# Two-stage window attention on eight cores: statistics of the own half from the resident tiles, of the other half on ScalarE

**Profile.** One profiled execution on the slowest core, in us unless ns is written; L12 is line 12 of the kernel. 1 busy time (PEld: TensorE's weight loads), 2 busy tenths in 40 slices (PEclk: granted clock), 3 DMA queues, 4 the chain that ended last, 5 costly groups with the idle time before them and its releaser, 6 DMA issues.

```text
span 642.6 us, 25016 instructions; the slowest of 8 cores (626.0 to 642.6 us)
## 1 busy us (share of the span) xinstructions
PE 441.9 (69%) x10476; PEld 356.8 (56%) x10476; DVE 492.3 (77%) x862; ACT 276.2 (43%) x514; POOL 315.0 (49%) x618
## 2 busy tenths in 40 slices
PE   0000000000468998998999999989999999989994
PEld 0000000000256886876888878878788877768874
DVE  2679987778736886885888888878888878848764
ACT  0000000000037664664666656656666566546651
POOL 6000000000277775765676776766767767655610
PEclk9999999999969999997999999999999999979996
DMA  8999999999107787886798887797777979786664
GB/s 241 324 348 343 334 342 341 345 338 339 50 1 160 197 199 183 214 207 162 189 219 217 213 221 193 205 224 182 208 211 201 227 195 212 169 205 154 174 160 138
DMA packets 81875, 141.04 MB, mean 219 GB/s; under 512 B 9570, under 2 KB 58980, under 8 KB 75620
## 3 DMA queue, kind: packets, MB, share of 16 engines
q1 hardware_dynamic: 80640, 138.45, 77.6%
q10 hardware_dynamic: 1124, 1.01, 0.6%
HBM read 76.50 MB, written 25.17 MB: 158 GB/s over the span
## 4 chain that ended last, share of the span: by engine, by line
PE 66%; DMA 18%; DVE 9%; issue 3%; POOL 1%; ACT 1%; SPq 1%; DVEq 0%; POOLq 0%
PE ps L565 62%; DMA stat_x<-stat_source 18%; DVE stats L387 5%; PE ps L670 4%; DVE part L391 1%; DVE folded_v L421 1%; SPq L200 1%; DVE x_buf L463 1%; ACT folded_v L531 1%; ACT folded_k L520 0%; POOL z_b L269 0%; DVE pl L457 0%; POOL pooled_b L269 0%; POOL z_a L269 0%; POOL pooled_a L269 0%
## 5 line engine op out<-in xcount | busy, mean ns | idle before, releaser
L520 ACT ACTIVATE folded_k<-ps 128x1536 f32<-128x1536 f32 x64 | 92.9, 1452 | 135.9 <-PE ps L565 135.9
L387 DVE BATCH_NORM_STATS2 stats<-stat_x 128x6 f32<-128x512 f32 x192 | 117.3, 676 | 33.8 <-DMA stat_x<-stat_source 33.6
L421 DVE TENSOR_TENSOR folded_v<-ps,folded_v 128x768 f16<-128x768 f32 (+1 forms) x128 | 91.0, 752 | 26.1 <-ACT folded_v L531 26.1
L507 ACT ACTIVATE kh_a<-pooled_a 128x128 f16<-128x128 f32 x64 | 19.9, 311 | 172.7 <-POOL pooled_b L269 172.7
L565 PE MATMUL ps<-ph,vw 96*128 96x64 f16 (+1 forms) x2048 | 90.5, 198 | 2.8 <-DVE pl L457 1.7
L531 ACT ACTIVATE folded_v<-ps 128x768 f16<-128x768 f32 (+1 forms) x128 | 76.3, 648 | 32.6 <-PE ps L565 32.6
L565 PEld LDWEIGHTS ps<-ph,vw 96*128 96x128 f16 (+1 forms) x2048 | 75.8, 106 | 25.0 <-issue 23.0
L565 PE MATMUL ps<-pl,vw 96*128 96x64 f16 (+1 forms) x1024 | 84.7, 196 | 0.0
L565 PE MATMUL ps<-part,same_group 128*128 128x1 f32 x2 | 0.6, 362 | 119.9 <-DVE part L391 119.9
L269 POOL TENSOR_SCALAR pooled_a<-pooled,rstd,shift 128x128 f32<-128x128 f32 x64 | 29.0, 453 | 107.1 <-DVE pooled L433 107.1
L313 POOL TENSOR_TENSOR rstd<-spread,power 128x2 f32<-128x2 f32 x1 | 0.7, 720 | 155.8 <-DVE spread L403 155.8
(11 more groups left out here) (104 smaller groups left out, 1110.6 us busy)
## 6 DMA issues: line engine op xcount, KB each, us to landing
stat_x<-stat_source SPq DMA_DIRECT2D x48, 1024.0 KB, 22.0
vw<-folded_v SPq DMA_DIRECT2D x384, 96.0 KB, 3.6
x_buf<-x SPq DMA_DIRECT2D x64, 384.0 KB, 6.1
y<-x_buf SPq DMA_DIRECT2D x64, 384.0 KB, 4.3
wkv<-Wkv ACTq DMA_DIRECT2D x1, 384.0 KB, 13.0
wq<-Wqt ACTq DMA_DIRECT2D x1, 256.0 KB, 16.5
wo<-Wo ACTq DMA_DIRECT2D x1, 192.0 KB, 8.1
out_bias<-out_bias_hl ACTq DMA_DIRECT2D x8, 0.4 KB, 6.5
```

The lines of the kernel that those rows point to most:

```text
L387: last = nc.vector.bn_stats(stats[:, i * (CHUNK // BN) + b, :], stat_x[k][:, BN * b:BN * b + BN])
L421: nc.vector.tensor_tensor(t[:, heads, 1], view, t[:, heads, 0], ALU.subtract).then_inc(v_fv, 1)
L507: nc.scalar.activation(kh_a[k][:], pooled_a[k][:], ACT.Copy)
L520: nc.scalar.activation(folded_k[n % 2][:].rearrange("p h s (w n) -> p (h s) w n", n=NK), acc(P_X, HEADS * PX).rearrange("p (s n w) -> p s ...
```

**Old kernel.**

| what | value |
|---|---|
| median of 3 runs | 643.16 us (638.02 to 649.9) |
| profiled execution, its own time | 644.49 us |
| span of its slowest core (of all cores) | 642.6 us (626.0 to 642.6) |
| busy: PE, PEld | 441.9 us (69%), 356.8 us (56%) |
| busy: DVE, ACT, POOL | 492.3 us (77%), 276.2 us (43%), 315.0 us (49%) |
| moved by DMA; HBM read, written | 141.04 MB; 76.50 MB, 25.17 MB |
| DVE aggregate of all statistics (part<-stats) | 162.26 us, lasting 5.36 us |
| DVE second maximum (pooled<-pool_half), mean of one | 513 ns, 64 times |
| first attention product on PE | 180.71 us |

**Reference program.**

```python
def _gn(v, G=32, eps=1e-5):          # v: (4, 256, 256, 192)
    g = v.reshape(B_, H_, W_, G, C_ // G)
    m = jnp.mean(g, axis=(1, 2, 4), keepdims=True)
    s = jnp.var(g, axis=(1, 2, 4), keepdims=True)
    return ((g - m) / jnp.sqrt(s + eps)).reshape(v.shape)

# _L0_conv_ref on _gn(x): windows of 8 x 8, shifted by 4, 6 heads of 32
xd = xw.reshape(b, nh, nw, DP, DR, DP, DR, c).max(axis=(4, 6))   # 2 x 2 maxima: 16 keys a window
q = (xq @ Wq + bq); k = (xd @ Wk + bk); v = (xd @ Wv + bv)
attn = jnp.where(mask, -jnp.inf, q * scale @ k.T + bias)
out = softmax(attn) @ v @ Wo + bo
x = x + out                                                      # float32 throughout
```

**Change tried.** The first stage now reads the own half as the 64 tiles of the second stage, in the order 10 to 63 and then 0 to 9, into the same 10 slots; tiles 0 to 9 stay there for the second stage. On each tile VectorE runs bn_stats (256 and 512 columns) and the two maxima of the keys, whose results are kept for all 64 steps; for the last six tiles the maxima come after the shift is known. The other half comes as 64 tiles of the same size into 5 buffers, and ScalarE sums each about a pivot (the mean of the first tile), once plain and once squared, with accum_out. GpSimd builds three combining matrices in place of one; TensorE makes the pivot from the first of them before the streams of ScalarE and VectorE begin, and pools the three parts at the end. The second stage has no maxima, and loads only tiles 10 to 63 again.

```diff
-STAT_COLS = H * W * GC // QUARTERS
-BN = 512
-CHUNK = 4 * BN
-CHUNKS = STAT_COLS // CHUNK
-STAT_BUFS = 8
+OTHERS = STEPS
+OTHER_BUFS = 5
+VALUES = H * W * GC
 WARM = 14
 ZS = 4
 AHEAD = 6
 SLOTS = 10
+OWN = [*range(SLOTS, STEPS), *range(SLOTS)]
+LATE = 8
+EARLY = STEPS - LATE
+LATE_POOLS = 6
+def others_before(place):
+    return min(OTHERS, place * OTHERS // (STEPS - SLOTS) + 1)
+def first_loads(slot):
+    return len(range(slot, STEPS, SLOTS))
...
-            for i in range(CHUNKS):
-                k = i % STAT_BUFS
-                if i >= STAT_BUFS:
-                    sp.wait_ge(v_stat[k], i // STAT_BUFS)
-                sp.dma_start(stat_x[k][:], stat_source[i]).then_inc(s_stat[k], 16)
-                if i == CHUNKS - STAT_BUFS:
-                    load(0)
-            for n in range(1, AHEAD):
-                load(n)
+            def load_other(i):
+                k = i % OTHER_BUFS
+                if i >= OTHER_BUFS:
+                    sp.wait_ge(a_other[k], i // OTHER_BUFS)
+                sp.dma_start(other_x[k][:], others[i]).then_inc(s_other[k], 16)
+            def load_own(place):
+                n = OWN[place]
+                k = n % SLOTS
+                if n >= 2 * SLOTS:
+                    sp.wait_ge(v_bn, 2 * (place - SLOTS) + 2)
+                elif n < SLOTS:
+                    sp.wait_ge(v_bn, 2 * OWN.index(n + SLOTS * (first_loads(k) - 1)) + 2)
+                sp.dma_start(x_buf[k][:], x[n]).then_inc(s_x[k], 16)
+            done = 0
+            for place in range(STEPS):
+                for i in range(done, others_before(place)):
+                    load_other(i)
+                done = others_before(place)
+                load_own(place)
...
-                if inside(j + AHEAD):
+                if SLOTS <= j + AHEAD < STEPS:
                     load(j + AHEAD)
...
-            done(nc.gpsimd.memset(channel_group[:], 1.0 / QUARTERS))
-            view = channel_group[:, 0:C].rearrange("p (g c) -> p g c", c=GC)
-            select(view, [[-QUARTERS, GROUPS], [0, GC]], 0, 1, ALU.is_ge, 0.0)
-            select(view, [[QUARTERS, GROUPS], [0, GC]], QUARTERS - 1, -1, ALU.is_ge, 0.0)
-            done(nc.gpsimd.tensor_copy(channel_group[:, C:CW], channel_group[:, CA:C]))
+            for t, rows, width, base in ((from_other, slice(0, 128), QUARTERS, 0), (from_a, slice(0, 128), GC, 0),
+                                         (from_b, slice(0, CB), GC, CA)):
+                done(nc.gpsimd.memset(t[:], 1.0))
+                view = t[rows, 0:C].rearrange("p (g c) -> p g c", c=GC)
+                select(view, [[-width, GROUPS], [0, GC]], base, 1, ALU.is_ge, 0.0)
+                select(view, [[width, GROUPS], [0, GC]], width - 1 - base, -1, ALU.is_ge, 0.0)
+                done(nc.gpsimd.tensor_copy(t[rows, C:CW], t[rows, CA:C]))
+            done(nc.gpsimd.tensor_copy(from_b[CB:128], from_b[0:CB]))
+            for t, weight in ((from_other, 1.0 / VALUES), (from_a, 0.5 / GC), (from_b, 0.25 / GC)):
+                done(nc.gpsimd.tensor_scalar(t[:], t[:], weight, None, ALU.mult))
...
-                pool.wait_ge(v_pool, n + 1)
+                pool.wait_ge(v_pool, OWN.index(n) + 1)
...
-            for i in range(CHUNKS):
-                if i == STAT_BUFS:
+            def halve(place):
+                n = OWN[place]
+                if place >= 2:
+                    dve.wait_ge(v_pool, place - 1)
+                view = x_buf[n % SLOTS][:].rearrange("p (w m n) -> p w m n", m=4, n=NK)
+                nc.vector.tensor_tensor(pool_half[place % 2][:], view[:, :, 0:2], view[:, :, 2:4],
+                                        ALU.max).then_inc(v_half, 1)
+            def quarter(place):
+                half = pool_half[place % 2]
+                dve.wait_ge(v_half, place + 1)
+                nc.vector.tensor_tensor(pooled[OWN[place]][:].rearrange("p n w -> p w n"), half[:, :, 0], half[:, :, 1],
+                                        ALU.max).then_inc(v_pool, 1)
+            def record(place):
+                n = OWN[place]
+                for s, cols in ((1, slice(0, TB)), (0, slice(TB, TX))):
+                    if place < EARLY:
+                        to = early[s][:, place]
+                    else:
+                        to = late[s][:, 3 + 6 * (place - EARLY):9 + 6 * (place - EARLY)]
+                    last = nc.vector.bn_stats(to, x_buf[n % SLOTS][:, cols]).then_inc(v_bn, 1)
+                return last
+            dve.wait_ge(s_other[0], 16)
+            for at, size in ((0, TOK), (TOK, TB)):
+                nc.vector.bn_stats(first_stats[:, at // TOK * 6:at // TOK * 6 + 6],
+                                   other_x[0][:, at:at + size]).then_inc(v_first, 1)
+            dve.wait_ge(v_first, 2)
+            nc.vector.bn_aggr(first[:], first_stats[:]).then_inc(v_first, 1)
+            dve.wait_ge(p_pivot, 1)
+            nc.vector.tensor_scalar(minus_pivot[:], acc(P_N, 1), -1.0, None, ALU.mult).then_inc(v_pivot, 1)
+            nc.vector.tensor_scalar(pivot[:], acc(P_N + 1, 2), VALUES / QUARTERS, None, ALU.mult).then_inc(v_pivot, 1)
+            counts = (TOK * EARLY, TB * EARLY)
+            for place in range(STEPS):
+                n = OWN[place]
+                if place == SLOTS:
                     constants()
-                k = i % STAT_BUFS
-                dve.wait_ge(s_stat[k], 16 * (i // STAT_BUFS + 1))
-                for b in range(CHUNK // BN):
-                    last = nc.vector.bn_stats(stats[:, i * (CHUNK // BN) + b, :], stat_x[k][:, BN * b:BN * b + BN])
-                last.then_inc(v_stat[k], 1)
-            for k in range(STAT_BUFS):
-                dve.wait_ge(v_stat[k], CHUNKS // STAT_BUFS)
-            nc.vector.bn_aggr(part[:], stats[:].rearrange("p r s -> p (r s)")).then_inc(v_part, 1)
-            dve.wait_ge(v_part, 1)
-            dve.wait_ge(p_mean, 1)
-            nc.vector.tensor_copy(moments[:, 0:1], acc(P_N, 1)).then_inc(v_chain, 1)
-            dve.wait_ge(v_chain, 1)
-            nc.vector.tensor_tensor(deviation[:], part[:, 0:1], moments[:, 0:1], ALU.subtract).then_inc(v_chain, 1)
+                    for s in range(2):
+                        nc.vector.memset(late[s][:, 0:1], counts[s]).then_inc(v_early, 1)
+                dve.wait_ge(s_x[n % SLOTS], 16 * (n // SLOTS if n >= SLOTS else first_loads(n % SLOTS)))
+                if place < STEPS - LATE_POOLS:
+                    halve(place)
+                record(place)
+                if place < STEPS - LATE_POOLS:
+                    quarter(place)
+                if place == EARLY:
+                    dve.wait_ge(v_bn, 2 * EARLY)
+                    for s in range(2):
+                        nc.vector.bn_aggr(late[s][:, 1:3], early[s][:].rearrange("p r s -> p (r s)")).then_inc(v_early, 1)
+                if place == EARLY + 1:
+                    dve.wait_ge(v_early, 4)
+                    for s in range(2):
+                        nc.vector.tensor_scalar(late[s][:, 2:3], late[s][:, 2:3], counts[s], None,
+                                                ALU.mult).then_inc(v_early, 1)
+                if place == STEPS - 3:
+                    for k in range(OTHER_BUFS):
+                        dve.wait_ge(a_other[k], len(range(k, OTHERS, OTHER_BUFS)))
+                    nc.vector.tensor_reduce(moments[:, 2], sums[:], AX.X, ALU.add).then_inc(v_other, 1)
+            dve.wait_ge(v_early, 6)
+            dve.wait_ge(v_bn, 2 * STEPS)
+            for s in range(2):
+                nc.vector.bn_aggr(aggregate[:, s], late[s][:]).then_inc(v_chain, 1)
             dve.wait_ge(v_chain, 2)
-            nc.vector.scalar_tensor_tensor(moments[:, 1:2], deviation[:], deviation[:], part[:, 1:2],
-                                           ALU.mult, ALU.add).then_inc(v_moments, 1)
+            nc.vector.tensor_tensor(moments[:, 0:2, 0], aggregate[:, :, 0], pivot[:], ALU.subtract).then_inc(v_chain, 1)
+            dve.wait_ge(v_chain, 3)
+            nc.vector.tensor_tensor(squares[:], moments[:, 0:2, 0], moments[:, 0:2, 0], ALU.mult).then_inc(v_chain, 1)
+            dve.wait_ge(v_chain, 4)
+            nc.vector.tensor_tensor(moments[:, 0:2, 1], squares[:], aggregate[:, :, 1], ALU.add).then_inc(v_moments, 1)
             dve.wait_ge(p_var, 1)
-            of_channels = acc(P_N + 2, 4).rearrange("p (k m) -> p k m", m=2)
-            nc.vector.tensor_tensor(spread[:], of_channels[:, :, 1], eps[:], ALU.add).then_inc(v_var, 1)
-            nc.vector.tensor_scalar(minus_mean[:], of_channels[:, :, 0], -1.0, None, ALU.mult).then_inc(v_chain, 1)
-            dve.wait_ge(v_chain, 3)
+            nc.vector.tensor_copy(of_channels[:].rearrange("p k m -> p (k m)"), acc(P_N + 4, 4)).then_inc(v_chain, 1)
+            dve.wait_ge(v_chain, 5)
+            nc.vector.tensor_tensor(squares[:], of_channels[:, :, 0], of_channels[:, :, 0],
+                                    ALU.mult).then_inc(v_chain, 1)
+            dve.wait_ge(v_chain, 6)
```

(106 more changed lines are left out.)

**Predicted.** It took the statistics as bound by transfers (DMA share 0.99, 339 GB/s) and the attention by PE (210.59 of 220 us). The sum was 643 - 1.5 - 1 - 2 = 638.5 us, range 627 to 650 us.

**Effect.** The edit cost 2.4% of the run time.

The changed kernel takes 657.13 us (median of 4 runs, 654.96 to 660.78) against 641.93 us for the kernel before in the same runs: a ratio of 1.0243, with a 95% interval of 1.0198 to 1.0288. It is slower by some 15 us, and outside the predicted range.

What follows compares the result with a forecast made beforehand.

Steps and rivals of the forecast that it cites:

- The same bytes at 339 GB/s, 1.16 us a tile: First stage: 128 tiles of 384 KB, 50.3 MB as before, take 148 us at the rate of the kernel before.
- The transfers stop until the pivot, some 10 us lost: Start of first stage: setup ends at 20 us, no buffer frees until about 24, transfers stop at about 14 us.
- The last ten tiles need 14 us of DVE: End of first stage: the last ten tiles come in 12 us, need 14 on DVE; records end near 165 us.
- ACT takes 2.0 us a tile and keeps up: First stage, other half: two passes of 0.81 us and accumulator reads, perhaps 2.0 us a tile, 128 us in all.
- The way to a slower kernel that the prediction named: First stage: ACT passes of 1.3 us end the other half at 188 us, kernel 661 us; chance of slower 0.12.
- Taking 68 us of work from DVE in the second stage brings about 2 us: Attention: DVE loses 64 x 1.07 us, nearly all off the path, as PE idles only 4%; gain 2 us.
- GpSimd finds its first maxima ready, 1 us more: Start of the attention: GpSimd finds its first maxima ready, a further gain of 1 us.
- the forecast's 170 us: End of first stage: the shift comes near 170 us instead of 171.3, a gain of 1.5 us.
- the chain to the shift: Records' end near 165 us to shift near 170: the long aggregate (5.4 us) goes, the chain gets longer.

**Why the prediction was wrong.**

The forecast was 638.5 us, a small gain; the kernel took 657.13 us against 641.93, a ratio of 1.0243 (1.0198 to 1.0288). The whole loss is in the first stage: scale and shift come at 185.0 us instead of 170.3 in the median core.

**The main cause is the first stage's stream of transfers. It moves the same bytes, but in rows of 3 KB instead of 8 KB, which lowers a saturated stream from 341 to 323 GB/s (318 to 329 by core), and it stands still at the start until the pivot is known.** Both were tested apart. Shorter rows alone, put into the kernel before, made it slower by a ratio of 1.0136 (1.0086 to 1.0186) and moved the shift from 170.3 to 181.0 us, of which 1.7 us is a longer aggregate. An early pivot alone, in the changed kernel, left a ratio of 1.0131 (1.0070 to 1.0192), about that of short rows alone. It brought the shift 6.4 us forward against the first profile, and 9.3 us against the changed kernel measured again on the chip of these tests. The forecast held the stop but not the lower rate. That long rows in the changed kernel would take away the rest was not tried.

Point by point:

- *The same bytes at 339 GB/s, 1.16 us a tile: this step failed.* The rate of before was taken for transfers of another form, without a reason. The trace after shows DMA shares of 0.99 to 1.00 at 318 to 329 GB/s on the eight cores. For the 50.3 MB of the stage that is 156 us at 323 instead of 147.5 at 341, some 8 us by these rates. Two kernels that differ only in the row, 3 against 6 KB, both in transfers of 768 KB, have 318 to 325 against 331 to 336 GB/s and their shifts at 182.8 and 175.5 us. Transfers of 384 or 768 KB with the same rows have the same rate.
- *The transfers stop until the pivot, some 10 us lost: right in kind and nearly in size.* GpSimd's setup ended at 22.1 us (estimated 20), the first freed buffer was asked for at 25.8 us (24 predicted), and by 40 us 3.4 MB were missing, 10 us at 341 GB/s. A part of them was lost behind the stop: from 26 to 35 us the DMA share was 0.89 at 226 GB/s on core 2, an estimated 2.7 us against 323 GB/s. ACT was busy for all 9 us of it, working off tiles that had landed, but what held the rate down no run shows. With the pivot at 9.6 us the shift came 6.4 to 9.3 us earlier, by the profile that it is set against.
- *The last ten tiles need 14 us of DVE: too little, by 1.8 us.* They took 15.8 us on core 2, from 163.95 to 179.7 us. The aggregate of the first 56 tiles falls among them (3.18 us) and was not in the sum. DVE did not wait for any of the ten; its last wait, at 160.1 us, was for the tile two places ahead of them. With the tile slots reused at wider spacing, so that the transfers ended near 168 instead of 170 us, the ten still took 15.8 us and the shift was no earlier.
- *ACT takes 2.0 us a tile and keeps up: right.* It took 1.84 us, with 0.92 us for a pass and its accumulator read, and from 35 us on it waited for data. The way to a slower kernel that the prediction named, ACT at 1.3 us a pass, did not happen; the kernel was slower for another reason.
- *Taking 68 us of work from DVE in the second stage brings about 2 us: no gain is shown.* DVE fell from 177 to 142 us of 220 and PE stayed at 209 to 211, as the reasoning had it. From shift to end the median core took 462.3 us instead of 466.6, but the same stretch was 466 to 469 us in the other executions of the changed kernel and of its two variants.
- *GpSimd finds its first maxima ready, 1 us more: it did not come.* From the shift to the first attention product the slowest core took 10.3 us, and 9.6 us before.

The terms nearly close. On the slowest cores the last record ends 17.6 us later, at 179.7 instead of 162.1 us; 8 us by the rate and 6.4 to 9.3 us by the stop are 14 to 17 us. From the last record to the shift it is 5.7 us instead of 9.0, as the single long aggregate is gone, which leaves 14.2 us at the shift of these cores. Against the forecast's 170 us the shift came 15 us late. By estimates from the figures above, the lower rate on the 118 tiles behind the stop makes 7 us of that, the slow stretch right behind the stop 2.7, the later restart 1.8, the last ten tiles 1.8 and the chain to the shift (5.7 us for 5) 0.7; about 1 us stays open.

The Trainium skill, DMA: Bandwidth & Descriptors, section "Why small descriptors are slow (HBM only)", tells of a fixed cost for each packet beside its bytes. The rates here fit such a form: at 341, 334 and 320 GB/s over 16 engines a row of 8 KB took one of them 384 ns, 6 KB 294 ns and 3 KB 154 ns, which is an estimated 15 ns a row and 0.045 ns a byte. What the 15 ns consist of, no run here shows. The same page, section "Measured (HBM→SBUF, 128 partitions, SWDGE, issued from GpSimd)", advises transfers of 1 MiB or more; in a queue kept full, these runs show no difference between 384 and 768 KB, and 1 MB was not run with short rows, so for such a stream the measurement speaks for the row.

**What to carry to other kernels.**

When a stage of loads sits at a DMA share of 0.99, as here, its time is bytes divided by a rate that goes with the length of its rows: before counting on equal bytes, take the rate from a saturated stretch with the same row length. When work on a stream first needs a small value, find out what that value waits for in the setup: here nothing but the order of GpSimd's constants cost 6 to 9 us. And once the arrivals of the last tiles are faster than their work, everything placed among them, an aggregate too, is added to the end in full.

**What the runs showed of the hardware.**

A saturated load stream gave 338 to 345 GB/s with rows of 8 KB, 331 to 336 with 6 KB and 313 to 329 with 3 KB (318 to 325 in the kernel that differs from that with 6 KB in nothing else), all at a DMA share of 0.99 to 1.01: the busy share doesn't show the difference, only the rate does. The size of a transfer, 384 or 768 KB, made none. An accumulator read on ACT is an instruction of its own, 187 ns, but it overlaps with the pass before it: 924 ns and 187 ns gave 0.92 us from one pass to the next.
